# Router weights of some expert blocks by transfers instead of products, and an earlier front, in an attention layer between two expert layers

### What is the reference?

```python
def ffn(x):                                   # 16 experts of 64, top 2, one shared expert of 256
    gates = softmax(xt @ Wg.T); scores, inds = top_k(gates, 2); scores /= sum(scores)
    h = silu(einsum('td,ehd->teh', xt, We_gate)) * einsum('td,ehd->teh', xt, We_up)
    y = sum over the two chosen experts of score * (h @ We_down)
    return y + sigmoid(xt @ Wsg.T) * (silu(xt @ Ws_gate.T) * (xt @ Ws_up.T)) @ Ws_down.T
x = x + 0.5 * ffn(layernorm(x))
x = x + attention(layernorm(x))
x = x + 0.5 * ffn(layernorm(x))
```

### Which lines change?

In chunks 1 and 2 of the first stage and all four of the second, blocks 4 to 7 (experts 8 to 15) no longer get their weights by a product each. One product per chunk (`sum_weights`) makes the eight rows of weights, ScalarE copies them to SBUF, SyncE stores them in DRAM and loads them back, each row broadcast to 64 partitions, into memory that the attention's stacks use at another time. In these blocks `times_u` writes its result over the up product in PSUM, and `times_c` multiplies that with the loaded weights; which PSUM bank a block uses, and what frees it, is worked out anew. In all chunks but the first of a stage, the next chunk's front stands one block sooner, its transpose in the middle of block 2. Statistics of the chunk after next, their inverse root on GpSimd and the normalisation move to other blocks, as do three steps of the out projection.

```diff
+SPREAD = ((1, 2), (0, 1, 2, 3))
+LO, HI, PIECE = 4, E * MH // P, 2
+STATS_AT = {(0, 0): 5, (0, 1): 3, (1, 0): 7, (1, 1): 8}
+SHIFT_AT = {(0, 0): 6, (0, 1): 4, (1, 0): 8, (1, 1): 9}
+NORM_AT = {(0, 0): 7, (0, 1): 5}
+def front_shift(use, c):
+    return -1 if c else first_lag(use, c)
+def experts_at(use, c):
+    return 8 if (use, c) == (1, 0) else 7 + front_shift(use, c)
+def spread(use, c):
+    return c in SPREAD[use]
+def by_transfer(use, g):
+    return spread(use, g // NF) and LO <= g % NF < HI
+def by_product(use, g):
+    return g % NF < NF - 1 and not by_transfer(use, g)
+def c_bank(use, g):
+    c, f = g // NF, min(g % NF, NF - 2)
+    doubled = c < CB if use == 0 else c >= CB
+    other = f < LO and f % 2 == 0 if spread(use, c) else (f + c) % 2 == 1
+    return EXTRA_BANK if doubled and other else C_BANK
+def u_bank(use, g):
+    f = g % NF
+    return (C_BANK, EXTRA_BANK)[f - HI + 2] if by_transfer(use, g) and f >= HI - 2 else U_BANKS[f % 2]
+def freed_by(use, at, bank):
+    users = [(2 * k, "h_ready" if by_transfer(use, k) else "su_done", k + 1)
+             for k in range(at // 2 + 1) if u_bank(use, k) == bank]
+    users += [(2 * k + 3, "h_ready", k + 1 + (k % NF == NF - 2))
+              for k in range(at // 2 + 1) if by_product(use, k) and c_bank(use, k) == bank]
+    return max((user for user in users if user[0] < at), default=(0, "h_ready", 0))[1:]
...
 SyncE
+            def spread_weights(use, c):
+                s, n = ffn_sems[use], SPREAD[use].index(c)
+                sp.wait_ge(s["cs_ready"], n + 1)
+                sp.dma_start(cd[use, c, :, :], lgT[0:2 * (HI - LO), :]).then_inc(c_stored[use], 16)
+                if n > 1:
+                    sp.wait_ge(s["h_ready"], SPREAD[use][n - 2] * NF + HI)
+                sp.wait_ge(c_stored[use], (n + 1) * 16)
+                weights = cd[use, c, :, :].rearrange("(f s) t -> s f t", s=2)
+                for i in range((HI - LO) // PIECE):
+                    for half in range(2):
+                        sp.dma_start(c_tiles(c)[half * MH:(half + 1) * MH, i * PIECE:(i + 1) * PIECE, :],
+                                     weights[half, i * PIECE:(i + 1) * PIECE, :].unsqueeze(0).broadcast_to([MH, PIECE, CH]))\
+                            .then_inc(c_spread[use][i], 16)
+            for c in SPREAD[0]:
+                spread_weights(0, c)
             store_parts(0)
...
+            for c in range(CB + 1):
+                spread_weights(1, c)
             for c in range(NCH - 1):
+                if c == NCH - 2:
+                    spread_weights(1, NCH - 1)
...
 GpSimd, first stage (the second likewise)
-                    if f == 0 and c + 1 < NCH:
-                        front(s, c + 1)
+                    if c == 0 and f == 0:
+                        front(s, 1)
+                    if SHIFT_AT.get((0, c)) == f:
+                        front(s, c + 2)
...
 ScalarE
+                def evac_cs(self, c):
+                    act.wait_ge(self.s["cs_psum"], SPREAD[self.use].index(c) + 1)
+                    act.activation(lgT[0:2 * (HI - LO), :], ps[0:2 * (HI - LO), FRONT_BANK, :], ACT.Copy).then_inc(self.s["cs_ready"], 1)
...
-                                if f == 3 + lag:
+                                if f == 3 + by and c == 0:
                                     self.evac_xT(c + 1)
-                                if f == 5 + lag:
+                                if f == 5 + by:
                                     self.evac_lgT(c + 1)
                             before(c, f)
                             if c or f:
                                 self.silu(c, f)
+                            if f == 3 + by and c and c + 1 < NCH:
+                                self.evac_xT(c + 1)
                             if f == 1 + lag and (c or not weights_out):
                                 self.evac_cT(c)
                             self.high_h(c * NF + f - 2)
+                            if f == 1 and spread(self.use, c):
+                                self.evac_cs(c)
-                            if f == 1 + lag and c + 1 < NCH:
+                            if f == 1 + lag and c == 0:
                                 self.norm(c + 1)
+                            if self.use == 1 and f == 0 and 0 < c < NCH - 1:
+                                self.norm(c + 1)
+                            if NORM_AT.get((self.use, c)) == f:
+                                self.norm(c + 2)
...
 TensorE
                 def turn_x(self, c, bank=FRONT_BANK):
                     pe.wait_ge(self.s["xn_ready"], c + 1)
+                    if spread(self.use, c - 1):
+                        pe.wait_ge(self.s["cs_ready"], SPREAD[self.use].index(c - 1) + 1)
...
-                    ge(pe, s["su_done"], g - 1)
-                    self.product(ps[:, U_BANKS[f % 2], :], wuh[:, f, :], wul[:, f, :], c).then_inc(s["u_psum"], 1)
+                    released, count = u_freed(self.use, g)
+                    ge(pe, s[released], count)
+                    self.product(ps[:, u_bank(self.use, g), :], wuh[:, f, :], wul[:, f, :], c).then_inc(s["u_psum"], 1)
...
-                    if g < 0 or g % NF == NF - 1:
+                    if g < 0 or not by_product(self.use, g):
                         return
...
+                def sum_weights(self, c):
+                    pe.matmul(ps[0:2 * (HI - LO), FRONT_BANK, :], sel[:].rearrange("p f m -> p (f m)")[:, LO * P:HI * P:MH],
+                              cT[:, c % 2, :], start=True, stop=True).then_inc(self.s["cs_psum"], 1)
...
+                            elif f == 2 and 0 < c < NCH - 1:
+                                self.up(c, f, lambda: self.turn_x(c + 1))
...
+                            if f == 1 and spread(self.use, c):
+                                self.sum_weights(c)
                             self.down(c * NF + f - 3)
                             if c + 1 < NCH:
-                                if f == 2 + lag:
+                                if f == 2 + lag and c == 0:
                                     self.turn_x(c + 1)
-                                if f == 4 + lag:
+                                if f == 4 + by:
                                     self.logits(c + 1)
-                                if f == 5 + lag:
+                                if f == 5 + by:
                                     self.turn_logits(c + 1)
...
 VectorE
-                    dve.tensor_tensor(su[:, g % 3, :], ps[:, U_BANKS[f % 2], :], sg[:, f % 2, :], ALU.mult).then_inc(s["su_done"], 1)
+                    u = ps[:, u_bank(self.use, g), :]
+                    dst = u if by_transfer(self.use, g) else su[:, g % 3, :]
+                    dve.tensor_tensor(dst, u, sg[:, f % 2, :], ALU.mult).then_inc(s["su_done"], 1)
...
-                    dve.wait_ge(s["c_psum"], c_no(g) + 1)
+                    if by_transfer(self.use, g):
+                        n = SPREAD[self.use].index(g // NF)
+                        dve.wait_ge(c_spread[self.use][(f - LO) // PIECE], (n + 1) * 2 * 16)
+                    else:
+                        dve.wait_ge(s["c_psum"], c_products(self.use, g))
...
+                    if by_transfer(self.use, g):
+                        dve.tensor_tensor(hidden(self.use, g), ps[:, u_bank(self.use, g), :], c_tiles(g // NF)[:, f - LO, :], ALU.mult)\
+                            .then_inc(s["h_ready"], 1)
+                        return
...
-                                if f == 6 + lag:
+                                if f == 6 + by:
                                     self.route(c + 1)
-                                if f == 7 + lag:
+                                if f == experts_at(self.use, c):
                                     self.experts(c + 1)
-                                if f == 8 + lag:
+                                if f == experts_at(self.use, c) + 1:
                                     self.weigh(c + 1)
                             after(c, f)
-                            if f == 9 and c + 2 < NCH:
+                            if STATS_AT.get((self.use, c)) == f:
                                 self.stats(c + 2)
...
 out projection in the second stage, chunks 0 and 1 (TensorE; ScalarE and VectorE follow it)
                         turn_o(k, 0, SIDE_BANK)
+                        if c and spread(1, c - 1):
+                            pe.wait_ge(second.s["h_ready"], (c - 1) * NF + HI)
                         turn_o(k, 1, EXTRA_BANK)
-                    if f in (2, 4):
-                        pe.wait_ge(at_done, k * TC + f - 1)
-                        turn_o(k, 1 + f // 2, SIDE_BANK)
-                    if f == 6:
+                    if f == 2:
+                        for i, bank in ((2, SIDE_BANK), (3, EXTRA_BANK)):
+                            pe.wait_ge(at_done, k * TC + i - 1)
+                            turn_o(k, i, bank)
+                    if f == 4:
                         turn_at(k, SIDE_BANK)
-                    if f == 8:
```

(85 more changed lines are left out.)

### What did one profiled run look like?

One profiled execution on the slowest core, in us unless ns is written; L12 is line 12 of the kernel. 1 busy time (PEld: TensorE's weight loads), 2 busy tenths in 40 slices (PEclk: granted clock), 3 DMA queues, 4 the chain that ended last, 5 costly groups with the idle time before them and its releaser, 6 DMA issues.

```text
span 466.8 us, 8494 instructions
## 1 busy us (share of the span) xinstructions
PE 432.7 (93%) x3056; PEld 234.0 (50%) x3056; DVE 367.1 (79%) x770; ACT 314.5 (67%) x628; POOL 174.7 (37%) x189
## 2 busy tenths in 40 slices
PE   1889999999995899999999999999898999999995
PEld 0556666676552323232323232333436777767673
DVE  2958777778868989999999999998537686877753
ACT  5364667665563788888888888887786555464543
POOL 5165555544562503030303131313213454454553
PEclk9999999999997899999999999999999999999999
DMA  8730000311652230203030200000000000000000
GB/s 246 164 67 12 0 3 0 118 64 42 204 206 82 74 119 3 93 2 92 2 93 2 92 2 3 3 2 2 0 2 1 1 0 1 1 25 22 1 22 23
DMA packets 21598, 22.07 MB, mean 47 GB/s; under 512 B 2962, under 2 KB 17170, under 8 KB 21556
## 3 DMA queue, kind: packets, MB, share of 16 engines
q1 hardware_dynamic: 21556, 21.53, 15.4%
HBM read 11.74 MB, written 9.44 MB: 45 GB/s over the span
## 4 chain that ended last, share of the span: by engine, by line
PE 73%; DVE 9%; ACT 8%; issue 4%; POOL 4%; DMA 1%; POOLq 0%; DVEq 0%; ACTq 0%
PE ps L1022 15%; PE ps L1008 11%; PE ps L795 7%; PE ps L975 7%; PE ps L797 6%; PE ps L796 6%; ACT pr L771 4%; PE ps L862 3%; PE ps L856 3%; PE ps L843 3%; PE ps L857 3%; PE ps L985 2%; POOL hl L496 2%; PE ps L914 2%; DVE pr L1231 1%
## 5 line engine op out<-in xcount | busy, mean ns | idle before, releaser
L771 ACT ACTIVATE pr<-ps 128x512 f32<-128x512 f32 (+2 forms) x320 | 153.7, 570 | 29.4 <-PE ps L1008 27.8
L496 POOL TENSOR_TENSOR hl<-pr,hh 128x512 fp32r<-128x512 f32 x79 | 101.9, 1291 | 94.8 <-ACT hh L596 94.8
L1318 DVE TENSOR_REDUCE m<-ps 128x2 f32<-128x1024 f32 (+1 forms) x96 | 108.2, 1172 | 1.9 <-PE ps L975 0.8
L1221 DVE TENSOR_TENSOR pr<-ps,pr 128x512 f32<-128x512 f32 x80 | 55.1, 689 | 53.4 <-ACT pr L566 41.9
L535 POOL TENSOR_SCALAR_AFFINE_SELECT pr<-pr 128x512 f32<-128x512 f32 x64 | 41.3, 659 | 142.8 <-ACT pr L771 142.8
L566 ACT ACTIVATE pr<-ps 128x512 f32<-128x512 f32 x80 | 47.6, 595 | 64.5 <-PE ps L797 63.6
L1008 PE MATMUL ps<-Qs,Ks 50*128 50x512 bf16 (+3 forms) x384 | 83.6, 330 | 2.8 <-ACT pr L771 2.2
L1022 PE MATMUL ps<-pr,Vs 128*9 128x512 f32 (+3 forms) x768 | 80.8, 493 | 0.9 <-POOL pr L535 0.9
L975 PE MATMUL ps<-Ks,Qs 48*128 48x512 bf16 (+3 forms) x384 | 72.5, 335 | 6.5 <-DVE m L1318 4.6
L1008 PEld LDWEIGHTS ps<-Qs,Ks 50*128 50x128 bf16 x384 | 25.1, 93 | 79.0 <-ACT pr L771 69.5
L1231 DVE TENSOR_TENSOR pr<-ps,pr 128x512 f32<-128x512 f32 x80 | 54.3, 681 | 1.7 <-POOL hl L496 1.5
(11 more groups left out here) (134 smaller groups left out, 626.0 us busy)
## 6 DMA issues: line engine op xcount, KB each, us to landing
rows<-oT SPq DMA_DIRECT2D x48, 128.0 KB
Qs<-rows SPq DMA_DIRECT2D x16, 256.0 KB, 3.5
Ks<-rows SPq DMA_DIRECT2D x16, 256.0 KB, 4.0
rows<-pads SPq DMA_DIRECT2D x2, 1024.0 KB, 11.3
x<-in_x SPq DMA_DIRECT2D x1, 768.0 KB, 10.3
out_dram<-x SPq DMA_DIRECT2D x3, 256.0 KB, 2.3
oT<-in_w_gate SPq DMA_DIRECT2D x1, 640.0 KB, 5.1
oT<-in_w_up SPq DMA_DIRECT2D x1, 640.0 KB, 6.3
```

Source lines behind the costliest of these rows:

```text
L496: pool.tensor_tensor(hl[:, g % 2, :], hidden(ffn_sems.index(s), g), hh[:, g % 2, :].bitcast(F32), ALU.subtract)\
L771: act.activation(pr[:, U % NPB, h:h + n, 0:w], ps[:, st_bank(i), 0:n * w].rearrange("k (h q) -> k h q", h=n), ACT.Exp)\
L1221: dve.tensor_tensor(su[:, g % 3, :], ps[:, U_BANKS[f % 2], :], sg[:, f % 2, :], ALU.mult).then_inc(s["su_done"], 1)
L1318: dve.reduce_max(old[:, pair:HQ:PAIRS], ps[:, banks[0]:banks[1] + 1, 0:w], AX.X).then_inc(a_done, 1)
```

### What were the times without the change?

| | us |
|---|---|
| time, median of 3 runs | 468.57 (468.08 to 469.04) |
| the profiled execution's own time | 468.49 |
| its span | 466.8 |
| TensorE busy | 432.7 (93%) |
| VectorE busy | 367.1 (79%) |
| ScalarE busy | 314.5 (67%) |
| GpSimd busy | 174.7 (37%) |

### What was predicted before the run?

The prediction took TensorE to set the pace in the expert stages and summed 468.6 - 4.0 - 0.8 + 0.7 = 464.5 us, with 461.5 to 468.3 us in 8 cases of 10.

### What happened to the run time?

Run time went up by 2.8%.

The changed kernel takes 482.15 us (481.76 to 482.91, 4 runs) against 468.54 us of the kernel before: ratio 1.0275, 95% interval 1.0247 to 1.0302. It is 13.6 us slower.

The account below looks back on a forecast made before the run.

Parts of the forecast that it names:

- A spreading product costs 0.22 us of a block, so 18 fewer save 4.0 us: Expert blocks on TensorE: 0.47 us instead of 0.69 without the product; 18 fewer save 4.0 us, 2.7 in the second stage.
- The transfers have time enough: Eight transfers per chunk, started in block 1, first needed by VectorE in block 5, four blocks of about 2.3 us later.
- The earlier front and statistics shorten the waits for GpSimd's low half by 0.8 us: Both expert stages: part of these waits, 2.9 us in the first stage, goes away, counted as 0.8 us saved.
- VectorE's 15.6 us busy of 20: Expert stages before the change: VectorE busy about 15.6 us of 20 us stretches, against TensorE's 19.23 and 19.57.
- A shorter block gives back 0.7 us: Expert blocks: little slack in the gate-to-down chain at 2.1 us, and the transpose waits for evacuated sums; 0.7 us lost.
- The strongest way to a slower kernel: Six changed chunks: evacuated sums and landed weights each hold TensorE about 1 us, ending near 470 us; any slower outcome 0.15.

### Why was the prediction wrong?

**Main cause.** The new order of the work on VectorE and ScalarE, more than the transfers, made the kernel slower. With the new order alone, every spreading product left in place, the kernel took 476.3 us against 469.2 us for the kernel before on the same chip: 7.1 us. With the transfers alone it took 470.9 us: 1.7 us. With both it takes 482.15 us, 13.6 us more than the kernel before: the two together cost more than the sum of each, so that beside the transfers the order costs 11.9 us, and beside the order the transfers cost 6.5. Putting the second stage's statistics, its normalisation, the expert masks of its first chunk and the out projection's steps back, with the transfers and the earlier front left in, brought it from 482.15 to 473.5 us. The changed order moves the out projection's sum from block 9 to block 6, the statistics from block 9 to 7 or 8 and, in chunks 1 and 2, the next chunk's front a block forward, onto blocks in which VectorE is already behind. VectorE is then busy for 1.9 us or more in nearly every 2 us from 374 to 388 us, the multiplications for the blocks come late, and TensorE stands: it is busy for 10.84 of these 14 us. In the kernel before VectorE was nearly as full at the end of the same chunk, 11.24 of the 12 us from 370 to 382, and TensorE did not stop.

**What nearly doubles it.** Some of VectorE's small operations wait, beside a GpSimd subtraction, for its end: the weight sum of 64 columns takes 1.3 us where it takes 0.23 us alone, while the index searches take 0.17 us beside a subtraction too. In the kernel before, VectorE had its masks and weight sums done in the gaps between subtractions; the new order slides them onto them. With the operands of these operations moved to PSUM and nothing else changed, the kernel took 475.8 us, so these waits and what follows from them are worth 6.3 of the 13.6 us. The length of the waits alone does not set the time: an estimate from the timelines, each small row of the second stage against the shortest of its line, makes them 2.4 us too long in the kernel before, 7.4 in the changed one, 2.0 with the operands in PSUM, and still 5.1 with the second stage's order put back, which is the faster of these two repairs. The Trainium skill, page "SBUF — State Buffer", section "Who interferes with whom", says that a VectorE instruction with two SBUF inputs contends with a GpSimd instruction that reads SBUF, and one with at most one SBUF input, outside the two-port modes, does not. By that rule the operands decide and not the work, and the traces agree: the same sum with one operand in PSUM took 0.232 us on average in the same place.

**What follows from it.** At the head of chunks 1, 2 and 3 TensorE's granted clock falls to 0.50, that is 1.2 of 2.4 GHz, in the second stage of the changed kernel; in that of the kernel before it stays at 1.00 until TensorE has done its last work. Ahead of the first fall TensorE was busy for 0.70 and 0.75 us of two stretches of 2 us. Over each of the three heads the missing clock adds up to 1.7 us (at the third 0.21 + 0.50 + 0.14 of 2 us each), so by this estimate it can account for at most about 5 us; no run isolates it. The clock is also low in every trace at the start of the attention, for longer in some: from 148 to 152 us it was 0.68 in the kernel before and 0.50 in the changed one. From the first stage's last transpose of router weights to the second stage's first, which is mostly attention, the traces show 247.1 us before, 247.8 in the changed kernel, 248.1 with the transfers alone and 248.9 with the operands in PSUM. So about 1.0 us of what the transfers alone seem to cost, and 1.8 of what is left with the operands in PSUM, lies there in these traces, and not in the chunks. Executions of the unchanged kernel differ by as much: 468.1 to 469.8 us at a mean granted clock of 0.985 to 0.987, 470.7 to 471.5 at 0.978 to 0.980.

Point by point:

- *A spreading product costs 0.22 us of a block, so 18 fewer save 4.0 us.* The price per block was right (0.47 us instead of 0.69 us), but **this step failed as a term of the sum**: it took TensorE's pace in the block for the pace of the chunk. With the transfers alone, at the third chunk of the second stage, 0.85 us was won from block 5 to the next chunk's block 0, and 0.75 us was given back in that chunk's block 1 alone. The transfers alone came out 0.33% slower than before, not 4 us faster.
- *The transfers have time enough.* Right, though the loads are four a chunk and not eight. They land 3.6 to 6.4 us after their issue, VectorE's list of waits has no wait for a transfer ahead of its multiplications, and multiplying in place in PSUM takes 0.700 us against 0.691 us.
- *The earlier front and statistics shorten the waits for GpSimd's low half by 0.8 us.* **Wrong in sign, and this is the step that hides the cause.** These waits of the weight loads rose from 2.9 to 5.6 us in the first stage and from 3.3 to 6.2 us in the second. In the first stage this cost little: its first three chunks took 85.8 us against 85.5, so the six products fewer won nothing there. The prediction read VectorE's 15.6 us busy of 20 as room. That is an average: at a chunk's end VectorE is full, and every operation moved there delays the two multiplications that feed ScalarE, GpSimd and TensorE.
- *A shorter block gives back 0.7 us.* Far too small for this order, and the length of the block was not the main reason: with one unread product put into each of the 24 blocks, so that they last as long as before, the kernel took 484.5 us.
- *The strongest way to a slower kernel: each new release point holds TensorE about 1 us a chunk, which ends near 470 us.* The slower outcome came by another way, through the order of the lists and the stretched small operations. In the second stage the transposes waited 0.7 us in all, for the normalised tokens, and VectorE waited for no transfer. That the transfers alone came out near 470 us is no sign of it: there too these waits were 0.7 us, and none was for a transfer.

What stays open: what makes the transfers and the new order together cost 4.8 us more than the two apart (13.6 against 1.7 + 7.1), and how the remaining 6.7 us of the run with operands in PSUM divide between work stacked in VectorE's last blocks, the normalisation ahead of the silu, and the clock, in the expert blocks and at the start of the attention.

### What carries over to other kernels?

Before work is moved between blocks, lay the side engine's instructions out block by block and compare their sum with the block's length; a busy share of 78% over 20 us says nothing about the blocks at a chunk's end, where it was 94% already in the kernel before. A saving on the busiest engine is worth something only as far as the next engine's slack reaches, and that slack is to be read where the work piles up. Where VectorE and GpSimd both read SBUF, look at which small operations fall beside a long GpSimd instruction: their durations show it at once, as one line has rows of 0.23 us and of 1.3 us.

### What did the runs show of the hardware?

- VectorE's mask and weight sum of 64 columns, with all operands in SBUF, last to the end of the GpSimd subtraction that began just ahead of them: 443.20 + 1.31 = 444.51 us against 443.16 + 1.27 = 444.43 us. It is not only operations with two tensors from SBUF: the negated mean, a single-input operation on four columns, took 0.82 us on average in the second stage, and 0.17 us in the kernel before. The subtraction itself is not longer for it (1.27 us at 443.16).
- More TensorE work is not always slower by its own price: 24 added products, about 24 x 0.23 = 5.5 us of work by the starts of the rows, raised the time by 2.4 us. That the rest fell into time in which TensorE would have stood fits this, but no run isolates it.
- TensorE's clock does not fall at every gap. In the run with the second stage's order put back, TensorE was busy for 3.41 and 2.58 us of two stretches of 4 us (434 to 442 us) at a granted clock of 1.00, which it kept afterwards; in the run with the added products for 2.49 and 2.35 us of two (382 to 390 us), at 1.00 as well.
